# A four-layer model on eight cores: twenty-three products of zeros between TensorE's jobs, and new orders on all engines

## The chip, the cores and the metric

The kernel runs on all 8 cores of one Trainium2 chip. Each core computes one batch element by itself, and no core waits for another. The time is the device time of the slowest core in microseconds (us). Of three runs of the kernel before, the median is 471.03 us (467.25 to 480.92).

## The reference

A batch element is 256 tokens by 512 channels, all in float32, and four layers follow one another:

```python
x = _L0_xattn_ref(x, ctx_2048, ...)          # RWKV-6 block: recurrence over 256 steps, then a gated MLP
x = _L1_xattn_ref(ctx_2048, x, mask, ...)    # 16-head cross attention of x over (ctx, x), then an MLP 512-2048-512
x = _L2_xattn_ref(x, ctx_2048, ...)          # a second RWKV-6 block
x = _L3_xattn_ref(x, ctx_2048, ...)          # one-head cross attention over ctx, 256 keys
```

A recurrent block normalises x, mixes each token with the one before it by five data-dependent mixtures (v, k, w, r, g), multiplies each mixture by its matrix, and runs for 32 heads of 16 channels

```python
def step(s, rkvw):
    a = k_t[..., :, None] * v_t[..., None, :]
    out = jnp.einsum('bhi,bhij->bhj', r_t, u * a + s)
    s = a + w_t[..., :, None] * s
    return (s, out)
```

after which the heads are normalised, gated, multiplied by Wo and added to x; then come a second layer norm, two products (`wfk`, `wfr`), a third (`wfv`) and the residual.

## The kernel before

**What sets the order.** Each engine works through a list of words written out by hand: `TENSOR_ORDER`, `SCALAR_ORDER`, `VECTOR_ORDER`, `GPSIMD_ORDER`, `SYNC_ORDER`. A word such as `pv.0` is a job (name and index); each list has three parts: layer 0 with the attention layer, an empty one, and layer 2 with the last layer (called layer 1 in the code and below: the second recurrence). An engine never takes a job out of its list's order, so a job that waits holds all that stand behind it. Between engines, semaphores say what is ready.

**Jobs of a recurrent block.** DVE takes the moments of x (`ma`) and normalises (`na`), TensorE (PE) transposes (`xt`), ACT writes channel-major rows, DVE makes the shifted input (`f`), PE multiplies (`w1`, lines 561 and 562), ACT takes the tanh, PE spreads it to five fields (`xf` for v, k, w, r; `xg` for g; line 546). DVE makes each field in two halves (`sv`, `sk`, ...: two instructions of line 1152 each), and DVE or POOL adds x (`av`, `ak`, ...: line 367). Then PE makes the products (line 516, eight of 128x256 per job): `pv`, `pk`, `pr`, `pg`, and by way of `pd1` and `pd2` the decay. A product of 128x128 by 128x256 in float32 is two PE instructions in the trace.

**The recurrence.** v goes to DRAM (`st`, line 415) and comes back spread over partitions (`ld`, line 426) into a ring of 5 tiles. For each of 16 tiles POOL multiplies by k (`kv`, line 1047), DVE scans (`scan`, line 1162, 2.28 us) and multiplies by r (`rs`, line 1170, 1.2 us), and PE sums over the heads' channels (`red`, line 660); when `red` is done the ring tile is free, and the load that is five tiles on may go. ACT copies the decay for each group of four tiles (`wrep`, line 815). At the end DVE reads the sums (`o`), ACT squares (`sq`), PE averages over heads (`ot`, line 594), and `oa`, `gn` and `wo` (line 600) follow, with moments, `yt`, and the products `fk` (line 609), `fr` (617) and `fv` (523).

**Jobs on the context.** `guest.0` to `guest.11` are products of other layers (eight or four instructions' worth, lines 516 and 523) that need nothing of the recurrence; they are put where PE has room, all into bank 7, and ACT reads them.

**The attention.** `lv`, `lk`, `lq` are products in two halves each; for each of 16 steps PE makes scores of two heads (`sc`, line 697, 32 rows of the array), DVE adds the mask and takes the maximum (line 1243), ACT takes the exponential (925), PE transposes (`tp`, line 706, eight of 128x128), ACT and DVE read the transposes, and four times PE multiplies by the values (`va`, line 719). Then `lo`, `nt`, `hd` (eight jobs of line 516) and `m2` (line 765).

**Banks.** `bank_plan` gives every PE job its PSUM banks and the semaphore that says that the bank's last user has been read; `claim` waits for it.

Of the kernel before, what the change touches and what calls it, by code (L numbers as in the profile page):

```python
# [13 lines left out]
P = 128  # L14
E = 512
NC = E // P
T = 256
# [44 lines left out]
TENSOR_ORDER = (  # L62
# [9 lines left out]
)  # L72
SCALAR_ORDER = (
# [9 lines left out]
)  # L83
VECTOR_ORDER = (
# [10 lines left out]
)  # L95
GPSIMD_ORDER = (
    "powa.0-1 cen.0 av.1 ak.1 ak.0 aw.1 aw.0 ar.0 ag.0-1 ar.1 kv.0-13 oa.0 kv.14-15 gn.0 powb.0-1 lr.0-1 rms ",
    " ",
    "powa.0 cen.1 powa.1 av.1 aw.1 ak.0 aw.0 ak.1 ag.0 ar.1 ar.0 kv.0-4 ag.1 kv.5-15 oa.0 gn.0 powb.0-1 ",
)  # L100
SYNC_ORDER = (
    "st.0 w.0 ld.0-3 st.1 ld.4-7 w.1 ld.8-14 w.2 ld.15 w.3 w.6 w.5 w.4 w.7 w.13 ",
    " ",
    "w.12 w.9 w.8 w.10 w.14 w.18 w.16 w.11 w.15 w.20 w.19 w.21 w.17 w.26 w.22 w.24 w.29-30 w.27 st.0 ld.0-5 st.1 "
    "ld.6-15 w.23 w.28 w.25 ",
)
REGION = 21504
# [11 lines left out]
TENSOR_WORDS = [(0 if name == "guest" else part // 2, name, i) for part in range(3) for name, i in words(TENSOR_ORDER[part])]  # L119
# [9 lines left out]
def fixed_banks(name, i):  # L129
# [11 lines left out]
    if name == "guest":  # L141
        return (7,)
# [36 lines left out]
def bank_plan():  # L179

    plan, last, turn = {}, {}, 0
    for word in TENSOR_WORDS:
        layer, name, i = word
        if name in ROTATING:
            banks = tuple(DENSE_BANKS[(turn + k) % NDENSE] for k in range(ROTATING[name]))
            turn += ROTATING[name]
        else:
            banks = fixed_banks(name, i)
        plan[word] = banks, [released(*last[b], b) for b in banks if b in last]
        for b in banks:  # L190
            last[b] = word
# [7 lines left out]
def program(nc, t, out):  # L199
    v_rows = nc.dram_tensor("v_rows", [2, NC, P, T], F32, kind="Internal").ap()  # L200
    with ExitStack() as ctx:
# [9 lines left out]
        s |= sem("ones", "ready", "s0_in", "edge", "stats1", "moments1", "rstd1", "normed1", "stats2", "moments2", "rstd2",  # L211
# [34 lines left out]
        nhalf = sb("nhalf", [P, 1])  # L246
        x = sb("x", [P, TT, E])
# [135 lines left out]
        with nc.Block() as block:  # L383
# [111 lines left out]
            def _(pe):  # L495
# [186 lines left out]

                def scores(layer, n):
# [85 lines left out]
                for layer, name, i in TENSOR_WORDS:  # L769
                    if name == "red":  # L770
                        reduce_states(layer, i)
                    elif name == "guest":
                        guest(layer, i)
                    elif name == "sc":
# [507 lines left out]

# [139 lines left out]
```

## Time and profile before

The profiled execution is of the slowest core, core 7.

| | |
|---|---|
| median of three runs | 471.03 us |
| the profiled execution, its own time | 473.45 us |
| its span (first to last instruction of core 7) | 471.7 us |
| spans of the eight cores | 459.0 to 471.7 us |
| busy: PE, DVE, POOL, ACT | 403.4, 231.0, 128.9, 127.1 us |
| mean granted TensorE clock, by core | 0.865 to 0.880 |

PE is busy most of the span, though it is not the limit everywhere: in the two recurrences DVE is nearly always busy, and PE waits between its jobs. The row PEclk of the page is the clock granted to TensorE in tenths of the full one; a matmul takes longer in proportion when it is lower. In the chain of waits the first column is the start, the second the duration, and `x16` counts instructions and weight loads together.

### The profile page before, as it was taken

Reading aid. Unit: us, or ns where it says so; the run is one execution under the profiler, and the core shown is the slowest. Engines: PE = TensorE matmul, PEld = TensorE weight load, DVE = VectorE, ACT = ScalarE, POOL = GpSimd, SP = SyncE. Lnnn points to the kernel's source line nnn. Section 1 sums busy time; section 2 is a strip of 40 time slices with the busy share of each in tenths; the row PEclk is TensorE's granted clock in tenths of the full one; section 3 lists DMA queues with packets and bytes.
Section 4 is the critical chain, followed back from the end, with each engine's and each line's share of the span. In section 5 each row is a group of like instructions: output and inputs, shape, how many; then the busy total and the mean of one; then the engine's idle time right before and its main releaser. Section 6 shows DMA issues by size and latency. Waiting matters only on the chain.

```text
span 471.7 us, 4572 instructions; the slowest of 8 cores (459.0 to 471.7 us)
## 1 busy us (share of the span) xinstructions
PE 403.4 (86%) x1702; PEld 248.0 (53%) x1702; DVE 231.0 (49%) x351; ACT 127.1 (27%) x272; POOL 128.9 (27%) x112
## 2 busy tenths in 40 slices
PE   2879699796699898999999999996896868876995
PEld 1367376532374465565575887442575545333643
DVE  3770998886521204536621000125619989946022
ACT  2003223213220114547733323001031223321212
POOL 1364967831000300000001000030539664901000
PEclk9979978687778787578999999997899799798899
DMA  8907687668392008200002274007065482900001
GB/s 204 306 9 187 168 213 188 176 179 288 95 346 89 0 0 271 86 1 1 1 1 76 103 267 165 13 0 264 6 153 140 114 217 58 321 23 0 0 0 46
DMA packets 25461, 56.31 MB, mean 119 GB/s; under 512 B 1728, under 2 KB 3136, under 8 KB 25440
## 3 DMA queue, kind: packets, MB, share of 16 engines
q1 hardware_dynamic: 25440, 56.03, 40.3%
q8 instruction: 14, 0.23, 0.2%
q14 instruction: 7, 0.06, 0.0%
HBM read 54.45 MB, written 1.57 MB: 119 GB/s over the span
## 4 chain that ended last, share of the span: by engine, by line
PE 65%; DVE 14%; issue 7%; DMA 6%; POOL 4%; ACT 2%; SPq 0%; POOLq 0%; DVEq 0%; ACTq 0%
PE banks L516 21%; PE banks L523 9%; PE banks L765 6%; DVE region L1162 5%; PE banks L706 4%; PE banks L697 4%; DMA region<-v_rows 4%; PE banks L609 4%; PE banks L617 3%; DVE region L1170 3%; POOL region L1047 2%; PE banks L660 2%; PE banks L719 2%; PE banks L561 2%; DMA small<-in_small 1%
## 5 line engine op out<-in xcount | busy, mean ns | idle before, releaser
L516 PE MATMUL banks<-region,slot 128*128 128x256 f32 x384 | 93.6, 405 | 3.7 <-DVE region L367 2.2
L516 PEld LDWEIGHTS banks<-region,slot 128*128 128x128 f32 x384 | 77.1, 204 | 20.1 <-issue 8.8
L1162 DVE TENSOR_TENSOR_SCAN region<-banks,region 128x1024 f32<-128x1024 f32 x32 | 72.2, 2277 | 10.8 <-POOL region L1047 6.9
L1047 POOL TENSOR_TENSOR region<-region 128x1020 f32<-128x1020 f32 x32 | 75.1, 2346 | 0.0
L1243 DVE CUSTOM_DVE_ANT_0 region<-banks,maskb 128x512 f32<-128x512 f32 x32 | 20.8, 687 | 40.5 <-PE banks L697 33.5
L660 PE MATMUL banks<-region,small 128*32 128x256 f32 x256 | 22.5, 452 | 20.1 <-DVE region L1170 20.0
L1170 DVE TENSOR_TENSOR region<-region,banks 128x1024 f32<-128x1024 f32 x32 | 37.6, 1203 | 0.1
L1030 POOL TENSOR_TENSOR lnbuf<-lnbuf,nhalf 128x1 f32<-128x1 f32 x8 | 5.1, 637 | 95.4 <-DVE lnbuf L1127 95.4
L516 PE MATMUL banks<-ctxT,slot 128*128 128x256 f32 x96 | 26.2, 433 | 2.1 <-ACT qT L916 2.1
L1280 DVE TENSOR_TENSOR x<-xn,banks 128x512 f32<-128x512 f32 x2 | 1.4, 690 | 53.8 <-PE banks L765 53.8
L765 PE MATMUL banks<-slot,region 128*128 128x512 f32 x64 | 27.6, 592 | 0.0
L367 POOL TENSOR_TENSOR region<-region 128x512 f32<-128x512 f32 x18 | 21.6, 1230 | 20.1 <-DVE region L1152 20.1
L1061 POOL TENSOR_SCALAR lsmall<-lsmall 128x2 f32<-128x2 f32 x1 | 0.2, 191 | 96.1 <-ACT region L949 96.1
L516 PEld LDWEIGHTS banks<-ctxT,slot 128*128 128x128 f32 x96 | 20.5, 219 | 8.3 <-ACT qT L916 2.9
L925 ACT ACTIVATE region<-region,lsmall 128x512 f32<-128x512 f32 x32 | 22.7, 712 | 7.8 <-DVE lsmall L1247 7.8
L660 PEld LDWEIGHTS banks<-region,small 128*32 128x32 f32 x256 | 6.3, 117 | 34.2 <-DVE region L1170 26.2
L706 PEld LDWEIGHTS banks<-small,region 128*128 128x128 f32 x128 | 17.1, 164 | 13.7 <-issue 10.0
L1152 DVE SCALAR_TENSOR_TENSOR region<-banks,small,region 128x256 f32<-128x256 f32 x40 | 16.2, 474 | 14.1 <-PE banks L546 14.1
L523 PE MATMUL banks<-slot,region 128*128 128x512 f32 x48 | 22.6, 628 | 0.0
L697 PE MATMUL banks<-lkT,qT 32*128 32x512 f32 x64 | 21.3, 817 | 1.5 <-DVE lsmall L1243 1.5
L609 PE MATMUL banks<-region,slot 128*128 128x256 f32 x64 | 19.9, 486 | 2.7 <-DVE region L1141 2.7
L706 PE MATMUL banks<-small,region 128*128 128x128 f32 x128 | 21.6, 324 | 0.6 <-issue 0.6
(150 smaller groups left out, 523.1 us busy)
## 6 DMA issues: line engine op xcount, KB each, us to landing
region<-v_rows SPq DMA_DIRECT2D x32, 512.0 KB, 6.5
slot<-in_l_w SPq DMA_DIRECT2D x8, 1024.0 KB, 9.2
slot<-in_r_wv SPq DMA_DIRECT2D x2, 1024.0 KB, 8.9
slot<-in_r_wk SPq DMA_DIRECT2D x2, 1024.0 KB, 8.6
slot<-in_r_wr SPq DMA_DIRECT2D x2, 1024.0 KB, 10.1
slot<-in_r_wg SPq DMA_DIRECT2D x2, 1024.0 KB, 14.6
slot<-in_r_wo SPq DMA_DIRECT2D x2, 1024.0 KB, 11.0
slot<-in_r_wfv SPq DMA_DIRECT2D x2, 1024.0 KB, 13.3
```

Source lines behind the costliest of these rows:

```text
L367: engine.tensor_tensor(v, v, ext[:, pair(p), 1:T + 1], ALU.add).then_inc(s[f"mixed_{f}{p}"], 1)
L516: i = pe.matmul(dst[:, o * T:(o + 1) * T], w[:, c, (2 * p + o) * P:(2 * p + o + 1) * P], v[:, c, :], start=(c == 0), stop=(c == NC - 1))
L523: i = pe.matmul(dst, v[:, c, span(h)], w[:, c, :], start=(c == 0), stop=(c == NC - 1))
L609: i = pe.matmul(d[q][:, o * T:o * T + T], w[:, c, (2 * q + o) * P:(2 * q + o + 1) * P], key_in[:, c, :], start=(c == 0), stop=(c == NC - 1))
L660: i = pe.matmul(O[32 * q:32 * q + 32, c % 2 * T:c % 2 * T + T], red[:, a, :], ring[n % RING][:, q, :], start=(a == 0), stop=(a == QUADS - 1))
L697: pe.matmul(d[k], qT[rows, c, tt * P:(tt + 1) * P], lkT[rows, c, :], start=True, stop=True).then_inc(s["l_scores"], 1)
L706: x_ = pe.transpose(d[k][:, kt * P:(kt + 1) * P], source[:, kt * P:(kt + 1) * P], ident)
L765: k = pe.matmul(b, hidden[:, c, span(tt)], slots[W2_SLOTS[c // 4]][:, c % 4, :], start=(c == 0), stop=(c == NF - 1))
L925: act.activation(p_, p_, ACT.Exp, bias=lsmall[:, 8 + 4 * tt + at:9 + 4 * tt + at], scale=1.0 / DH, accum_out=lsmall[:, 24 + tt * NH + h:25 ...
L1047: pool.tensor_tensor(tile[:, :, 1:T], tile[:, :, 1:T], kT[:, c:c + 1, 0:T - 1].broadcast_to([P, 4, T - 1]), ALU.mult).then_inc(s["kv"], 1)
L1162: dve.tensor_tensor_scan(states, wrep, states, 0.0, ALU.mult, ALU.add).then_inc(s["scanned"], 1)
L1170: dve.tensor_tensor(tile, tile, two(r_now)[:, c % 2:c % 2 + 1, :].broadcast_to([P, 4, T]), ALU.mult).then_inc(s["rs"], 1)
```

## The change

**New jobs.** A tile `zeros` (128x256) is set to zero by DVE at the start, and a job `warm` multiplies its first 128 columns by the whole of it into bank 7: one product of 128x256, which nobody reads. It waits until the last real user of bank 7 has been read, and no later job waits for it. Twenty-three such jobs stand in PE's list: four after `xf.0-1` and one after `pd1.0` in layer 0, three late in its recurrence, four after `m2.0-1`, two after `xt.0-1` of layer 1, four in its recurrence, and five in the last layer. All else that is computed stays.

**New orders.** All five lists are rewritten. `REGION` shrinks by 512 columns that were unused.

```diff
 TENSOR_ORDER = (
-    "xt.0-1 w1 xf.0-1 xg.0-1 pv.0 pk.0 pd1.0 pd2.0 pr.0 pv.1 pd2.1 pg.0 red.0-2 pk.1 red.3 pr.1 cf.0 red.4-5 pg.1 "
+    "xt.0-1 w1 xf.0-1 warm.0-3 pv.0 pd1.0 warm.4 xg.0-1 pk.0 pd2.0 pr.0 pv.1 red.0 pg.0 red.1 pk.1 red.2 pg.1 red.3 "
...
-REGION = 21504
+REGION = 20992
...
-TENSOR_WORDS = [(0 if name == "guest" else part // 2, name, i) for part in range(3) for name, i in words(TENSOR_ORDER[part])]
+TENSOR_WORDS = [(0 if name in ("guest", "warm") else part // 2, name, i) for part in range(3) for name, i in words(TENSOR_ORDER[part])]
...
-    if name == "guest":
+    if name in ("guest", "warm"):
         return (7,)
...
-        for b in banks:
-            last[b] = word
+        if name != "warm":
+            for b in banks:
+                last[b] = word
...
+        zeros = sb("zeros", [P, T])
...
+                def keep_running(layer, i):
+
+                    b, = claim(layer, "warm", i)
+                    if i == 0:
+                        pe.wait_ge(s["zeros"], 1)
+                    pe.matmul(b[:, 0:T], zeros[:, 0:P], zeros[:, :], start=True, stop=True)
+
...
+                    elif name == "warm":
+                        keep_running(layer, i)
...
+                dve.memset(zeros[:, :], 0.0).then_inc(s["zeros"], 1)
                 dve.memset(nhalf[:, :], -0.5).then_inc(s["ones"], 1)
```

**DVE at the start of layer 0,** before: twelve half fields (six fields' halves), then the sum for v.

```order
L1117 TENSOR_SCALAR region<-region 128x512
L1152 SCALAR_TENSOR_TENSOR region<-banks,small,region 128x256 x12
L367 TENSOR_TENSOR region<-region 128x512
L1102 TENSOR_REDUCE s0_mean<-small 128x4
L1104 TENSOR_SCALAR s0_mean<-s0_mean 128x4
L1106 TENSOR_TENSOR small<-small,s0_mean 128x64
L1098 TENSOR_SCALAR sameu<-small 128x128 x4
L1099 TENSOR_SCALAR gn<-small 128x8
L1152 SCALAR_TENSOR_TENSOR region<-banks,small,region 128x256 x8
```

And now (line 1152 is 1165 here, 367 is 371):

```order
L1130 TENSOR_SCALAR region<-region 128x512
L1165 SCALAR_TENSOR_TENSOR region<-banks,small,region 128x256 x6
L371 TENSOR_TENSOR region<-region 128x512
L1165 SCALAR_TENSOR_TENSOR region<-banks,small,region 128x256 x14
L1115 TENSOR_REDUCE s0_mean<-small 128x4
L1117 TENSOR_SCALAR s0_mean<-s0_mean 128x4
L1119 TENSOR_TENSOR small<-small,s0_mean 128x64
L1111 TENSOR_SCALAR sameu<-small 128x128 x4
L1112 TENSOR_SCALAR gn<-small 128x8
```

The sum for v, for which PE's `pv.0` waits, stands six instructions earlier. On PE at the same place four products of zeros now stand ahead of `pv.0`, and the jobs of the field g have moved behind it.

**PE from `wo` to `fk` of layer 1,** before: the last context products (`guest.10-11`, slot6), `cf.1`, four reductions, then `ot`, `wo`, `yt`, `fk`.

```order
L660 MATMUL banks<-region,small 32x256 x12
L523 MATMUL banks<-slot6,qT 128x512 x8
L591 MATMUL banks<-region,sameu 128x256 x2
L660 MATMUL banks<-region,small 32x256 x16
L594 MATMUL banks<-region,small 128x512
L600 MATMUL banks<-slot1,region 128x512 x8
L530 MATMUL banks<-small,xn 128x128 x8
L609 MATMUL banks<-region,slot8 128x256 x16
```

And now (660 is 664, 523 is 527, 594 is 598, 600 is 604, 530 is 534, 609 is 613):

```order
L527 MATMUL banks<-slot6,qT 128x512 x4
L664 MATMUL banks<-region,small 32x256 x12
L692 MATMUL banks<-zeros 128x256
L664 MATMUL banks<-region,small 32x256 x4
L692 MATMUL banks<-zeros 128x256
L598 MATMUL banks<-region,small 128x512
L604 MATMUL banks<-slot1,region 128x512 x8
L527 MATMUL banks<-slot6,qT 128x512 x4
L534 MATMUL banks<-small,xn 128x128 x8
L613 MATMUL banks<-region,slot8 128x256 x16
```

`guest.11` has moved out of the recurrence to the place between `wo` and `yt`, and in layer 0 `guest.3` has made the same move. Single zeros stand around the last reduction.

**PE at the start of the attention,** before: `lk`, `lq`, `lv.1`, the first scores, then scores and transposes in turn, with `lk.1` (slot5) in the middle of them.

```order
L516 MATMUL banks<-xT,slot3 128x256 x8
L523 MATMUL banks<-slot6,xT 128x512 x4
L697 MATMUL banks<-lkT,qT 128x512 x2
L516 MATMUL banks<-xT,slot3 128x256 x8
L697 MATMUL banks<-lkT,qT 128x512 x6
L706 MATMUL banks<-small,region 128x128 x8
L697 MATMUL banks<-lkT,qT 128x512 x2
L706 MATMUL banks<-small,region 128x128 x8
L697 MATMUL banks<-lkT,qT 128x512 x2
L706 MATMUL banks<-small,region 128x128 x8
L697 MATMUL banks<-lkT,qT 128x512 x2
L516 MATMUL banks<-xT,slot5 128x256 x8
```

And now (697 is 708, 706 is 717):

```order
L520 MATMUL banks<-xT,slot3 128x256 x8
L520 MATMUL banks<-xT,slot5 128x256 x8
L708 MATMUL banks<-lkT,qT 128x512 x4
L520 MATMUL banks<-xT,slot3 128x256 x8
L708 MATMUL banks<-lkT,qT 128x512 x2
L717 MATMUL banks<-small,region 128x128 x8
L708 MATMUL banks<-lkT,qT 128x512 x2
L527 MATMUL banks<-slot6,xT 128x512 x4
L708 MATMUL banks<-lkT,qT 128x512 x2
L717 MATMUL banks<-small,region 128x128 x16
L708 MATMUL banks<-lkT,qT 128x512 x2
```

`lk.1` stands ahead of the scores, `lq.1` and `lv.1` among the first of them; from `lv.1` on no product of the full array stands between scores and transposes until `guest.4`, which now comes after `tp.13`.

## Rows read from the trace of the kernel before

**Rows 1.** The page, busy time and the granted clock in 40 slices.
```profile
PE 403.4 (86%) x1702; PEld 248.0 (53%) x1702; DVE 231.0 (49%) x351; ACT 127.1 (27%) x272; POOL 128.9 (27%) x112
...
PEclk9979978687778787578999999997899799798899
```

**Rows 2.** Busy time by stretch, core 7; the seventh column is the granted clock.
```profile
core 7: us, PE busy (x) PEld busy (x) DVE busy (x) ACT busy (x) POOL busy (x), PEclk, DMA share, GB/s
...
26.10:32.90 6.80, 5.57 (x13) 4.54 (x14) 6.13 (x17) 0.00 (x0) 3.22 (x4) 0.50 0.01 2
...
186.50:198.40 11.90, 11.90 (x38) 6.22 (x36) 6.04 (x20) 7.22 (x20) 0.00 (x0) 0.50 0.42 158
198.40:203.60 5.20, 5.20 (x14) 4.20 (x13) 2.07 (x6) 0.67 (x2) 0.00 (x0) 0.50 0.00 0
203.60:229.00 25.40, 25.40 (x171) 14.21 (x171) 15.62 (x44) 17.29 (x44) 0.00 (x0) 0.81 0.00 1
...
260.00:318.00 58.00, 58.00 (x208) 38.98 (x206) 5.40 (x7) 10.05 (x25) 4.33 (x2) 1.00 0.30 108
318.40:323.00 4.60, 1.28 (x8) 0.84 (x8) 2.76 (x7) 0.77 (x3) 0.78 (x1) 1.00 0.45 93
323.00:329.90 6.90, 5.88 (x12) 2.05 (x12) 3.30 (x8) 1.26 (x3) 0.00 (x0) 0.51 1.03 382
...
427.70:432.30 4.60, 1.28 (x8) 0.85 (x8) 2.83 (x7) 0.83 (x3) 0.78 (x1) 1.00 0.00 0
432.30:439.10 6.80, 5.85 (x14) 4.71 (x15) 4.82 (x12) 1.20 (x3) 0.00 (x0) 0.50 0.00 0
...
457.00:468.00 11.00, 8.51 (x37) 5.40 (x34) 4.04 (x11) 2.99 (x8) 0.00 (x0) 1.00 0.06 21
```

**Rows 3.** The same view of core 3, from the first scores to the last transposes.
```profile
181.00:226.00 45.00, 44.59 (x285) 25.76 (x282) 29.07 (x86) 30.90 (x79) 0.00 (x0) 0.81 0.10 35
```

**Rows 4.** Timeline of core 7, start of layer 0: the half fields on DVE.
```profile
20.73 4.79 DVE L1152 SCALAR_TENSOR_TENSOR region<-banks,small,region 128x256 f32<-128x256 f32 x12 [3.25 <-PE banks L546]
```

**Rows 5.** The chain that ended last, core 7, outside the attention.
```profile
27.33 6.45 PE banks L516 x16
...
37.57 7.45 DMA region<-v_rows
...
128.80 9.85 PE banks L609 x32
...
237.39 3.46 PE banks L516 x16
...
324.02 1.19 PE banks L561 x2
...
330.24 0.63 PE banks L561 x2
...
433.25 10.02 PE banks L609 x32
443.27 6.87 PE banks L617 x16
```

**Rows 6.** The same chain in the attention.
```profile
188.67 2.01 PE banks L697 x4
190.67 1.90 PE banks L706 x8
...
206.14 1.21 PE banks L706 x8
207.35 1.27 PE banks L697 x4
```

**Rows 7.** Timeline of core 7: waits on PE and DVE (in brackets the idle time before).
```profile
94.61 4.47 DVE L1162 TENSOR_TENSOR_SCAN region<-banks,region 128x1024 f32<-128x1024 f32 x2 [2.04 <-ACT banks L815]
...
185.37 1.40 PE L697 MATMUL banks<-lkT,qT 32*128 32x512 f32 x4 [1.47 <-DVE lsmall L1243]
...
385.02 2.29 DVE L1162 TENSOR_TENSOR_SCAN region<-banks,region 128x1024 f32<-128x1024 f32 x1 [2.33 <-POOL region L1047]
...
414.73 1.93 PE L660 MATMUL banks<-region,small 128*32 128x256 f32 x32
```

More of the change, by code:

```diff
@@ L62 @@
 TENSOR_ORDER = (
[9 rows of a table removed]
[11 rows of a table added]
 )
 SCALAR_ORDER = (
[9 rows of a table removed]
[9 rows of a table added]
 )
 VECTOR_ORDER = (
[10 rows of a table removed]
[10 rows of a table added]
 )
 GPSIMD_ORDER = (
-    "powa.0-1 cen.0 av.1 ak.1 ak.0 aw.1 aw.0 ar.0 ag.0-1 ar.1 kv.0-13 oa.0 kv.14-15 gn.0 powb.0-1 lr.0-1 rms ",
+    "powa.0-1 cen.0 av.1 aw.0-1 ak.1 ak.0 ar.0-1 ag.1 ag.0 kv.0-11 oa.0 kv.12-15 gn.0 powb.0-1 lr.0-1 rms ",
     " ",
-    "powa.0 cen.1 powa.1 av.1 aw.1 ak.0 aw.0 ak.1 ag.0 ar.1 ar.0 kv.0-4 ag.1 kv.5-15 oa.0 gn.0 powb.0-1 ",
+    "powa.0 cen.1 powa.1 av.1 ak.0-1 aw.0 ar.1 aw.1 ar.0 kv.0-6 ag.1 kv.7 ag.0 kv.8-15 oa.0 gn.0 powb.0-1 ",
 )
 SYNC_ORDER = (
-    "st.0 w.0 ld.0-3 st.1 ld.4-7 w.1 ld.8-14 w.2 ld.15 w.3 w.6 w.5 w.4 w.7 w.13 ",
+    "st.0 ld.0-2 w.0 ld.3 st.1 ld.4-7 w.1 ld.8-12 w.2 ld.13-15 w.3 w.6 w.4-5 w.13 w.9 w.7 w.11 ",
     " ",
-    "w.12 w.9 w.8 w.10 w.14 w.18 w.16 w.11 w.15 w.20 w.19 w.21 w.17 w.26 w.22 w.24 w.29-30 w.27 st.0 ld.0-5 st.1 "
-    "ld.6-15 w.23 w.28 w.25 ",
+    "w.10 w.19 w.16 w.14-15 w.17 w.8 w.25 w.20 w.12 w.18 w.23 w.21-22 w.26 w.24 w.27 w.29-30 st.0 ld.0-3 st.1 ld.4-12 "
+    "w.28 ld.13-15 ",
 )
-REGION = 21504
+REGION = 20992
 def words(text):
@@ L210, in program @@
         s |= sem(*[f"w{i}" for i in range(SLOTS)])
-        s |= sem("ones", "ready", "s0_in", "edge", "stats1", "moments1", "rstd1", "normed1", "stats2", "moments2", "rstd2",
+        s |= sem("ones", "zeros", "ready", "s0_in", "edge", "stats1", "moments1", "rstd1", "normed1", "stats2", "moments2", "rstd2",
                  "normed2", "ext1", "ext2", "sx1", "sx2", "mix0", "mix_k", "mix_r", "tanh_a", "tanh_b", "tanh_d")
```

50 rows, old and new, of tables (SCALAR_ORDER, TENSOR_ORDER, VECTOR_ORDER) are left out of this document.

## The prediction

> **What bounds the kernel now.** I read the page first. PE is busy 403.4 of 471.7 us, and the granted clock is rarely full [rows 1]. A low clock makes PE's jobs longer without showing as idle time, so the next view is busy time by stretch beside the clock [rows 2]. Three levels appear. At 0.50 (1.2 GHz) core 7 stands several times, mostly after PE has had little to do: from 318.4 to 323.0 PE is busy 1.28 of 4.60 us, and then the clock is 0.51 over 6.9 us; from 427.7 to 432.3 it is busy 1.28 of 4.60 us, and then 0.50 for 6.8 us. 26.1 to 32.9 is such a stretch too. In the attention the clock reads 0.50 for 17.1 us, 186.5 to 203.6, although PE is busy all of it; it comes back after `lk.1`, eight products of the full array, has run from 198.4 on. At 0.81 the core stands from 203.6 to 229.0, with PE busy throughout, and at 1.00 (2.4 GHz) from 260 to 318, also busy throughout [rows 2]. Third, the chain of waits says whose time counts: PE's jobs outside the recurrences, DVE's scans and the reloads of v inside them [rows 5 to 7].
>
> **The price of one job of zeros.** Eight products of 128x256 take 3.46 us at 1.00 [rows 5], so one takes 0.43 us, 0.53 at 0.81 and 0.87 at 0.50: 23 of them are 9.9 us at full clock. It costs only where PE would otherwise have started something. Most of them stand before a job that waits for another engine.
>
> **Front of layer 0.** v's sum moves ahead of six of twelve half fields on DVE: 4.79 / 12 x 6 = 2.4 us earlier for `pv.0` [rows 4]. `pv.0` itself took 6.45 us in the 0.50 stretch against 3.46 for the same work at 1.00 [rows 5]; four zeros (1.7 us) now fill the gap ahead of it, and I take it that the clock holds: 3.0 us. They wait for the reader of k's second half, the first field on DVE, so they are done before v is ready. v is then stored and reloaded (7.45 us for the first load [rows 5]), and the scans begin 5.4 us sooner. The jobs of g and `pd1` now stand ahead of `pk.0`, which leaves k ready when it was, still ahead of the v that now binds: v came in at 37.57 + 7.45 = 45.0 and comes in at about 39.6. The context's load, as large as one of v's, also moves from ahead of the first four of these behind three; a fifth of 7.45, 1.5 us, is the most that can bring, and I count nothing for it. **-5.4.**
>
> **Recurrence of layer 0.** 16 scans and 16 products with r fill DVE. It waits 2.04 us for a copy of the decay, which on ACT stood behind `guest.1` [rows 7]; the new list puts it ahead. Against that DVE's `pg.1` now stands between two scans and may wait for PE, and `guest.2` stands ahead of the last two reductions. `guest.3` leaves. I set the sum at **0**, between -2.0 and +4.3 (one product job of 3.46 / 0.81 in the way [rows 5]).
>
> **`wo` to `fk`, layer 0.** `guest.3` (half of 6.87 us [rows 5] at 0.81, so 4.2 us) fills the pause of the layer norm, and PE reaches the transposes about 1.1 us late. `fk` took 9.85 us; as `fr` with the same columns takes 6.87 at 1.00, it would take 8.5 at 0.81 [rows 5]: 1.4 saved. **-0.3.**
>
> **Attention.** `lq.1` and `lv.1` now stand where PE waited 1.47 us for the first maxima [rows 7], and full products stand before, between and after the first three scores. I take it that the clock doesn't fall there, as on core 3, which stays at 0.81 from 181 to 226 [rows 3]. 17.1 us at 0.50 would be 17.1 x 0.50 / 0.81 = 10.6 at 0.81: 6.5 saved. That holds if PE stays the bound; the 1.47 us I leave for the low end. **-6.5.** From `m2` back to `lo` nothing changes: `hd` and `m2` run at 1.00, PE-bound.
>
> **Front of layer 1.** Four zeros behind `m2` and two behind `xt` go into the gap of 318.4 to 323.0. `w1` runs mostly at half clock: its instructions of line 561 take 1.19 us where the last take 0.63 [rows 5]. Over the stretch of 323.0 to 329.9 PE is busy 5.88 us at 0.51 [rows 2], which at 1.00 would be 3.0: 2.9, less 0.3 that I keep for DVE, which feeds it piece by piece. **-2.6.** The gap ahead of `pv.0` in this layer has no zeros, and I take nothing there.
>
> **Recurrence of layer 1.** DVE waited 2.33 us for POOL, whose tile had come late because `red.3` stood behind `guest.8` on PE [rows 7]; now it stands ahead. **-2.0**, between 0 and -2.3.
>
> **Tail of layer 1.** `guest.11` no longer stands ahead of the last four reductions (1.93 us for 32 instructions [rows 7]); three of the four jobs are then done before: 1.4, of which I count 1.2. `fk` took 10.02 us; at 1.00 it is the 6.87 of `fr` [rows 5]: 3.1. `guest.11` fills the pause, 3.4 of 4.6 us, and holds `yt` up by 0.2. **-4.1.**
>
> **Last layer.** It is never below 1.00, so its five zeros (2.2 us) can only cost; PE has 2.5 us free there [rows 2], in pieces. **+0.3**, at most 2.2.
>
> **Sum.** -5.4 + 0 - 0.3 - 6.5 - 2.6 - 2.0 - 4.1 + 0.3 = -20.6, against the profiled execution's 473.45: 452.9. The median of the three runs is 2.4 lower, 471.03; that goes to the low end. I forecast **453**. Of the 20.6 us, 16.6 are clock (3.0 + 1.4 + 6.5 + 2.6 + 3.1), but only 5.6 of these (3.0 + 2.6) hang on zeros; real products hold the rest.
>
> A rule of the Trainium skill bears on the 0.81. First the row: with PE busy 58.00 of 58.00 us the clock reads 1.00 from 260 to 318, after 0.81 up to 229 [rows 2]. "TensorE: Matmul & The Clock Gate", Part 1, says that a limiter of peak current brings a whole die to 13/16 once three of its cores run dense matmuls, and holds it while the load lasts. By that, the densest stretch would be at 0.81 already, which the trace contradicts.
>
> **The rivals.**
>
> *Zeros don't hold the clock (0.12).* The rows show only that little work is followed by 0.50; a product of zeros is not in them. Then 3.0 and 2.6 fall away, and the context products still fill the pauses of the layer norms: 453 + 5.6 = 459, with 0.50 again after 26 and 323.
>
> *The new lists wait in the recurrences (0.16).* Each reload must follow its reduction, and every PE job placed between two of them delays it: a job of eight products takes 4.3 us at 0.81. For it: `pg.0`, `pk.1`, `pg.1`, `cf.0`, `pr.1` now stand between the first five reductions, and `pg.1` on DVE waits for PE. Against it: the ring is five tiles deep, which is 17 us of DVE. If two such waits come in full and the 2.0 isn't saved, 453 + 8.6 + 2.0 = 464.
>
> *The clock falls in the attention and stays down (0.09): slower.* In the rows it came back only after `lk.1`, and `lk.1` now stands ahead; between 186.5 and 198.4 scores and transposes alone, PE busy 11.90 of 11.90 us, left it at 0.50 [rows 2]. If PE waits among the first scores after `lv.1`, nothing lifts it until `guest.4`. A step of scores and transposes takes 2.01 + 1.90 at 0.50 against 1.27 + 1.21 at 0.81 [rows 6]: 1.43 more, 20 us over the 14 steps up to `tp.13`; values and `guest.4` at half clock add some 5. 453 + 25 = 478, slower than before. That is 1.8 us a step, so it decides once 0.50 covers more than 10 of the 14 (18 us); with fewer, the gains elsewhere outweigh it. Against it: from 203.6 to 229.0 the same mix kept 0.81 [rows 2], as on core 3 [rows 3], and the wait of 1.47 us that went before the fall is filled.
> A sentence of the skill speaks for this rival: the same page, Part 4, has it that a transpose doesn't count as work for the clock gate in the way that a matmul does. The trace has both sides: half clock through a mix that is half transposes, and 0.81 through the same mix.
>
> *The 0.81 lasts longer (0.05).* PE has less idle time, on all cores at once. If 260 to 318 ran at 0.81 too, 58 x (1 / 0.8125 - 1) = 13.4 us more: 466. The trace of before gives no reason for its end near 229.
>
> **How the numbers follow.** The main case has 0.58, and in it 445 to 460: the low end takes off the 2.0 of layer 0's recurrence, the 1.5 of the attention's wait, the context's 1.5 and the median's 2.4; the high end adds the 4.3 and 1.9 more for the last layer. The range of 445 to 469 takes in the first, second and fourth rival and leaves out the slow attention and the tails. A measurement of this kernel tells 2% from no change, that is under 461.6 or over 480.5. Faster: nearly all of the main case, the zeros that don't hold in most of theirs, a third of the second rival, 0.72. Slower: a third of the slow attention and mishaps that add up, 0.06. Within 2%: 0.22.
>
> **What would show it.** In the changed profile: 0.50 gone after 26, 323 and 432 (the last two some 17 and 20 us earlier); `pv.0` near 3.5 us and the first load of v landed near 39.6; clock 0.81 or 1.00 and PE busy from the first scores to `tp.13`; `fk` of layer 1 near 6.9 us; no wait of POOL for v behind `guest.8`. I am wrong if 0.50 stands in the attention for longer than 17 us, if the DVE waits in either recurrence add to more than 5 us, or if the slowest core is slow for a load of v that came late.

## The result

| us | before | changed |
|---|---|---|
| median of all runs beside each other | 475.98 (467.25 to 482.08) | 465.92 (434.01 to 491.0) |
| the runs that the ratio counts | 467.25, 471.03 | 434.01, 436.23 |
| profiled execution, span of its slowest core | 471.7 | 460.4 |

The ratio is **0.9275**, 95% interval 0.9085 to 0.9465: faster, by 34.0 us (435.1 against 469.1). I had forecast 20.6 us less, 453, with 445 as the low end; both runs that count lie below it. The comparison leaves out runs in which one die is slower than the other; a run with 0.81 on all cores, as the profiled one of before, passes it.

The changed kernel's profiled execution is useful because its cores differ. Their span and mean granted clock:

```profile
core 0: 439.3 us, clock 0.939
core 1: 433.7 us, clock 0.941
core 2: 459.6 us, clock 0.863
core 3: 460.4 us, clock 0.862
core 4: 433.9 us, clock 0.956
core 5: 426.7 us, clock 0.972
core 6: 443.9 us, clock 0.910
core 7: 445.9 us, clock 0.911
```

The same program takes 427 to 460 us on eight cores, and the clocks go in pairs: 0-1, 2-3, 4-5, 6-7. The page of its slowest core, 3, beside [rows 1]:

```profile
PE 416.0 (90%) x1748; PEld 256.0 (56%) x1748; DVE 233.9 (51%) x352; ACT 127.6 (28%) x272; POOL 128.5 (28%) x112
...
PEclk9998886788888788999999999999888777788887
```

PEclk shows two stretches of 7 and 8. In the trace cores 2 and 3 are at 0.81 from 30 to 188 and again from 321 to 459; 6 and 7 from 29 to 188; 0 and 1 from 351 to the end; 4 and 5 never. Core 7, which was at 0.81 in both kernels until some time in the attention, answers [rows 2]. Busy time by stretch, the seventh column is the granted clock:

```profile
core 7: us, PE busy (x) PEld busy (x) DVE busy (x) ACT busy (x) POOL busy (x), PEclk, DMA share, GB/s
24.50:27.90 3.40, 3.37 (x16) 2.96 (x16) 2.68 (x7) 0.00 (x0) 2.36 (x3) 1.00 0.01 5
171.10:188.00 16.90, 16.69 (x64) 8.82 (x64) 7.93 (x27) 9.13 (x23) 0.00 (x0) 0.81 0.50 130
188.00:223.00 35.00, 34.14 (x266) 20.97 (x268) 25.79 (x71) 25.82 (x65) 0.00 (x0) 1.00 0.37 118
...
301.00:306.60 5.60, 3.84 (x20) 2.63 (x18) 3.73 (x9) 1.74 (x5) 0.78 (x1) 1.00 0.51 136
306.60:312.00 5.40, 4.79 (x20) 1.80 (x20) 2.37 (x6) 0.85 (x3) 0.00 (x0) 1.00 0.92 291
...
410.00:417.00 7.00, 6.72 (x31) 5.95 (x32) 4.18 (x11) 0.52 (x2) 0.00 (x0) 1.00 0.01 2
```

Every stretch of 0.50 that the forecast wanted gone is gone: ahead of v, in the attention, behind `m2`, and behind `wo` of layer 1. Some in the recurrences remain. The chain of waits of core 7 (start, us, what; `x16` is sixteen matmul instructions, two to a product) has the jobs of [rows 5]:

```profile
24.53 3.69 PE banks L520 x16
...
125.54 8.66 PE banks L613 x32
...
410.28 7.14 PE banks L613 x32
417.42 6.87 PE banks L621 x16
```

`pv.0` takes 3.69 us instead of 6.45, `fk` 8.66 instead of 9.85 (at 0.81) and 7.14 instead of 10.02. Core 7 ends at 445.9 instead of 471.7. So the steps happened; what has to be explained is the rest.

### The profile page after: what moved, and what is told of

Read it like the earlier page. It is cut to its first block, busy times and chain, and to the rows that moved or that the text cites. A ratio compares the mean times of both kernels' runs of the same rounds, so it can differ in the third digit from the quotient of the medians.

```text
span 460.4 us, 4665 instructions; the slowest of 8 cores (426.7 to 460.4 us)
## 1 busy us (share of the span) xinstructions
PE 416.0 (90%) x1748; PEld 256.0 (56%) x1748; DVE 233.9 (51%) x352; ACT 127.6 (28%) x272; POOL 128.5 (28%) x112
## 4 chain that ended last, share of the span: by engine, by line
PE 67%; DVE 15%; DMA 7%; POOL 5%; issue 3%; ACT 2%; SPq 1%; DVEq 0%; ACTq 0%
PE banks L520 21%; PE banks L527 9%; DVE region L1175 6%; DMA region<-v_rows 6%; PE banks L776 6%; PE banks L613 4%; PE banks L621 4%; PE banks L717 3%; POOL region L1060 3%; PE banks L708 3%; PE banks L604 3%; DVE region L1183 3%; DVE region L1165 2%; PE banks L730 2%; PE banks L550 1%
## 5 line engine op out<-in xcount | busy, mean ns | idle before, releaser
L520 PE MATMUL banks<-region,slot 128*128 128x256 f32 x384 | 98.3, 419 | 3.4 <-POOL region L371 3.4
L520 PEld LDWEIGHTS banks<-region,slot 128*128 128x128 f32 x384 | 79.9, 211 | 21.2 <-issue 8.7
L664 PE MATMUL banks<-region,small 128*32 128x256 f32 x256 | 24.2, 469 | 10.2 <-DVE region L1183 10.2
L776 PE MATMUL banks<-slot,region 128*128 128x512 f32 x64 | 27.6, 592 | 0.0
L527 PE MATMUL banks<-slot,region 128*128 128x512 f32 x48 | 24.2, 663 | 0.0
L1217 DVE SCALAR_TENSOR_TENSOR region<-region,banks 128x512 f32<-128x512 f32 x4 | 2.8, 688 | 39.9 <-PE banks L527 39.9
L776 PEld LDWEIGHTS banks<-slot,region 128*128 128x128 f32 x64 | 12.2, 190 | 14.9 <-issue 14.6
L717 PEld LDWEIGHTS banks<-small,region 128*128 128x128 f32 x128 | 14.2, 143 | 11.0 <-issue 5.8
L613 PE MATMUL banks<-region,slot 128*128 128x256 f32 x64 | 17.3, 439 | 2.6 <-DVE region L1154 2.6
## 6 DMA issues: line engine op xcount, KB each, us to landing
slot<-in_l_w SPq DMA_DIRECT2D x8, 1024.0 KB, 12.7
```

What stands on the lines that cost most here:

```text
L520: i = pe.matmul(dst[:, o * T:(o + 1) * T], w[:, c, (2 * p + o) * P:(2 * p + o + 1) * P], v[:, c, :], start=(c == 0), stop=(c == NC - 1))
L527: i = pe.matmul(dst, v[:, c, span(h)], w[:, c, :], start=(c == 0), stop=(c == NC - 1))
L613: i = pe.matmul(d[q][:, o * T:o * T + T], w[:, c, (2 * q + o) * P:(2 * q + o + 1) * P], key_in[:, c, :], start=(c == 0), stop=(c == NC - 1))
L664: i = pe.matmul(O[32 * q:32 * q + 32, c % 2 * T:c % 2 * T + T], red[:, a, :], ring[n % RING][:, q, :], start=(a == 0), stop=(a == QUADS - 1))
L717: x_ = pe.transpose(d[k][:, kt * P:(kt + 1) * P], source[:, kt * P:(kt + 1) * P], ident)
L776: k = pe.matmul(b, hidden[:, c, span(tt)], slots[W2_SLOTS[c // 4]][:, c % 4, :], start=(c == 0), stop=(c == NF - 1))
```

## The experiments

**How they are read.** The mean clocks fall into two groups, both cores of a pair nearly always into the same. I call a pair *clean* if both its cores are in the upper group (the kernel before: 0.903 and more; the changed one: 0.955 and more, its other pairs' lower core at 0.941 and less; in every other kernel the groups are at least 0.025 apart), and *at 0.81* otherwise, and give the median, over the clean pairs of all runs, of the pair's longer span. That leaves the 0.81 out of every comparison. Kernels of one group ran on one chip with the kernel before; there were four chips.

**First group: zeros or orders.** `e1`: the 23 `warm` words deleted. `e2`: old lists, with them.

```diff
-    "xt.0-1 w1 xf.0-1 xg.0-1 pv.0 pk.0 pd1.0 pd2.0 ...
+    "xt.0-1 w1 xf.0-1 warm.0-3 xg.0-1 pv.0 pk.0 pd1.0 warm.4 pd2.0 ...
```

`e3`: the tile filled with data.

```diff
-                dve.memset(zeros[:, :], 0.0).then_inc(s["zeros"], 1)
...
+                dve.wait_ge(s["x_in0"], 16)
+                dve.tensor_copy(zeros[:, :], x[:, 0, 0:T]).then_inc(s["zeros"], 1)
```

`a1`: the changed kernel again. Expected, in this order:

> The changed kernel's five lists without any of the 23 products of zeros. Theory A (the orders carry the gain, the zeros only 5.6 us of it, and the missing 10 to 20 us of 0.81 clock have nothing to do with zeros): about 5 to 6 us above the changed kernel's fastest runs, 440 to 443 us; 0.50 again at about 26 and after the end of m2 in layer 1; almost no 0.81. Theory B (the zeros keep the chip from entering the 0.81 level, by holding the clock where it would otherwise fall and come back): 0.81 again from about 36 or 67 until about 200 or later on most cores, and 450 to 460 us.

> The old orders with the 23 products of zeros placed where the changed kernel has them. Theory A: only the gaps at 26 and 318 hold their clock, some 5 us less than before (465 to 468), 0.50 in the attention stays, 0.81 up to about 200 to 229 stays. Theory B: the 0.81 level goes too, 445 to 457 us. The attention's 17 us at 0.50 stay in both theories, since no zeros stand there.

> The changed kernel, but the tile that warm multiplies holds the first 256 columns of x instead of zeros: the same products, now of real data. If the clock follows what the array is fed with (a product of zeros draws little current): more 0.81 and 5 to 15 us slower than the changed kernel. If only the fact that products run counts: same time as the changed kernel within 1%.

> The changed kernel again, on the same chip as the three others, to have its fast time and its clocks beside them: 434 to 437 us in its fast runs, all cores at a mean clock of 0.95 or more, 0.81 absent or short. If the level of 0.81 comes and goes by chance in this kernel, its runs spread over 434 to 470 with mean clocks from 0.86 to 0.98.

| chip of this group | clean pairs, us | pairs at 0.81 |
|---|---|---|
| before | 453.4 | 24 of 72 |
| e1, orders only | 435.6 | 11 of 32 |
| e2, zeros only | 451.4 | 17 of 56 |
| e3, data for zeros | 430.8 | 9 of 28 |
| a1, changed | 431.1 | 9 of 28 |

The orders bring 17.8 us, the zeros 4.5 on top of them (forecast: 5.6) and 2.0 on the old lists. The 0.81 comes in about a third of the pairs whatever the kernel, and with data in place of zeros as often. Four runs of before had no pair at 0.81: 454.77 to 459.65. Theory B falls. `e2`'s ratio to before is 0.9986 (0.9847 to 1.0124).

That 0.81 isn't tied to what PE does is seen in `e1`, core 7, which leaves it in the middle of the dense MLP:

```profile
230.00:283.80 53.80, 53.80 (x194) 42.12 (x194) 2.33 (x5) 11.50 (x30) 1.25 (x3) 0.81 0.44 137
284.30:311.00 26.70, 26.70 (x65) 12.06 (x64) 6.25 (x12) 2.12 (x3) 4.34 (x2) 1.00 0.21 69
```

**Second group: the attention, and which zeros.** `x1` puts the changed PE, ACT and DVE lists from `lxt` to `m2` into the kernel before, `x2` puts the old ones into the changed kernel:

```diff
-    ... lk.0 lq.0 lk.1 sc.0-1 lq.1 sc.2 tp.0 sc.3 lv.1 sc.4 tp.1-2 ...
+    ... lk.0 lq.0 lv.1 sc.0 lq.1 sc.1-3 tp.0 sc.4 tp.1 sc.5 tp.2 sc.6 lk.1 ...
```

`x3` deletes `warm.5-7` and `warm.14-22`. `b1` is the kernel before.

> The kernel before once more, for a profile with some pairs of cores that never show 0.81 (in the profile shown, all eight had 138 to 162 us of it). Theory A (the level of 0.81 comes over a pair of cores by chance, whatever the kernel): the pairs without it span 446 to 458 us, those with it 463 to 472. Theory B (0.81 belongs to this kernel's old orders): all eight cores show it again.

> The kernel before with the attention of the changed one alone (from lxt to m2 on PE, ACT and DVE; no zeros). If real products among the first scores hold the clock there: 0.50 gone in the attention, and on cores without 0.81 6.5 to 9 us less than before, from the first scores to m2 about 99 us where e1 and the changed kernel have 98 to 100. If the new attention needs the fuller pipeline that the zeros and the other stages leave: no gain, 0.50 again for 14 to 17 us.

> The changed kernel with the attention of before (PE, ACT and DVE from lxt on). If the order among the scores is what holds the clock: 0.50 back in the attention for 14 to 17 us, and 6.5 to 9 us more than the changed kernel on cores without 0.81 (438 to 441 instead of 431). If the fall came from elsewhere (the clock level with which the cores enter the attention): no 0.50 there, and the same time as the changed kernel.

> The changed kernel without the twelve products of zeros that stand late in the two recurrences and in the last layer; the eleven ahead of pv.0, behind pd1.0, behind m2 and behind xt of layer 1 stay. If only gaps ahead of PE-bound work matter: the same time as the changed kernel within 1 us on cores without 0.81, and the stretch from the last context step to the end 0 to 2 us shorter. If the single zeros between late reductions hold the clock for wo and ot: ot, wo at half clock again and 1 to 3 us more.

| chip of this group | clean pairs, us | pairs at 0.81 |
|---|---|---|
| before, with b1 | 453.4 | 42 of 48 |
| x1, attention only | 445.9 | 20 of 24 |
| x2, attention undone | 439.6 | 10 of 24 |
| x3, eleven zeros | 432.1 | 8 of 24 |

Alone, the attention's order brings 7.5 us (four clean pairs against six of before); taken out of the changed kernel it costs 8.5 against 431.1, from the first group's chip, or 7.6 to 9.3 against 432.0 and 430.3 from the two others. In `x2` the fall is back on five of the eight cores, on a clean core (2) too, 1.5 us of waiting ahead of it. Timeline of PE, the bracket is the idle time before and who ended it:

```profile
165.58 1.13 PE L687 MATMUL banks<-lkT,qT 32*128 32x512 f32 x4 [1.48 <-DVE lsmall L1235]
166.64 1.13 PE L696 MATMUL banks<-small,region 128*128 128x128 f32 x8
167.70 2.07 PE L687 MATMUL banks<-lkT,qT 32*128 32x512 f32 x4
169.70 1.97 PE L696 MATMUL banks<-small,region 128*128 128x128 f32 x8
```

and its stretches:

```profile
168.00:181.00 13.00, 13.00 (x36) 7.20 (x35) 6.75 (x21) 6.74 (x18) 0.00 (x0) 0.50 0.84 277
181.00:205.00 24.00, 24.00 (x181) 13.69 (x180) 16.83 (x49) 17.81 (x45) 0.00 (x0) 1.00 0.31 88
```

That is the place and the wait of [rows 7]. The wait doesn't always bring the fall: the old order has it, 1.47 or 1.48 us, on all 48 profiled cores (before, `b1`, `e2`, `x2`, `y2`, `z2`), and 43 fell; core 3 of [rows 3] is one of the other five. The new order has no such wait, and none of its 112 profiled cores fell among scores and transposes. In `x1`, core 7, all stays at 0.81, with everything outside the attention as before:

```profile
170.00:185.00 15.00, 15.00 (x59) 9.32 (x58) 6.37 (x21) 7.79 (x21) 0.00 (x0) 0.81 0.00 1
185.00:198.00 13.00, 12.79 (x58) 6.61 (x56) 7.11 (x22) 7.55 (x20) 0.00 (x0) 0.82 0.58 147
```

Without 0.81, the first scores to `m2` take 107.0 or 108.6 us where the clock fell (20 cores), 100.5 where the old order kept it (two cores, `x2` 5 and `y2` 0), and 99.5 to 99.6 in the new order. So the fall costs 6.5 to 8.1 us and the rest of the old order 1.0. Both theories of `x1` and `x2` are told apart: it is the order among the scores. Whether the full products among them or the wait that they fill is what counts wasn't tried. `x3` shows that twelve of the zeros bring nothing that can be measured (432.1; the changed kernel has 430.3 to 432.0 on the other chips). `b1` had all pairs at 0.81 again; on this chip, unlike the first, the old lists had it far more often than the new. `x3`'s ratio came out as 0.9157, the largest gain measured, for a kernel no faster than the changed one: no run of before on this chip was free of 0.81.

**Third group: layer 0, and `guest.11`.** `y1`: the changed kernel with all five old lists up to the attention (SP's with two later loads added). `y2`: the kernel before with the changed ones there, without zeros. `x4`:

```diff
-    ... guest.10 red.12-14 warm.16 red.15 warm.17 ot.1 wo.0-1 guest.11 yt.0-1 ...
+    ... guest.10 red.12-14 warm.16-17 guest.11 red.15 ot.1 wo.0-1 yt.0-1 ...
```

> The changed kernel with layer 0 up to the attention as it was before (all five queues, none of the eight zeros there). Two chips so far: on one, pairs of cores showed the level of 0.81 in 38 of 44 cases with the old kernel and in 18 of 48 with kernels that have the new layer 0; on the other in about a third with every kernel. Theory A (0.81 depends on the chip alone): pairs here as often at 0.81 as the changed kernel's. Theory C (the old layer 0, in which the clock falls at 57 and comes back at 63, brings 0.81 a few us later): as often as in the kernel before, clearly more often than in the changed kernel. On pairs without it, 5 to 6 us more than the changed kernel (436 to 437 against 431).

> The kernel before with layer 0 up to the attention of the changed one, without zeros. Theory A: pairs at 0.81 as often as the kernel before has them on this chip. Theory C: as seldom as the changed kernel. On pairs without 0.81, 4 to 5 us less than before's 453.

> The changed kernel with guest.11 back in the recurrence of layer 1, ahead of the last reduction, and nothing between wo and yt. If a real product in the pause of the layer norm is what keeps fk's clock: fk of layer 1 near 10 us instead of 6.9 to 7.1, 0.50 after wo, and 3 to 4 us more than the changed kernel on pairs without 0.81. If the pause is too short to matter: fk near 7 and the same time within 1 us.

> The changed kernel on the chip of the three others: 434 to 436 us where no pair is at 0.81, pairs without it at 429 to 433. Theory A: pairs at 0.81 as often as before has them on this chip. Theory C: less often, if before has them in most runs here.

| chip of this group | clean pairs, us | pairs at 0.81 |
|---|---|---|
| before | 454.6 | 10 of 44 |
| y1, layer 0 undone | 436.4 | 3 of 24 |
| y2, layer 0 only | 448.9 | 6 of 24 |
| x4, guest.11 back | 436.4 | 4 of 24 |
| a2, changed | 430.3 | 1 of 24 |

`a2` against before: **0.9456** (0.9425 to 0.9487), 433.0 to 434.54 where no pair is at 0.81, before 457.14 to 460.10. Layer 0 is worth 5.7 to 6.1 us. `guest.11` is worth 6.1, more than either expectation (0 to 1, or 3 to 4). In `x4`, core 0, 0.50 is back behind `wo`:

```profile
389.00:396.00 7.00, 4.14 (x11) 1.53 (x9) 4.40 (x10) 0.00 (x0) 1.33 (x2) 0.99 0.00 0
396.00:403.00 7.00, 5.94 (x17) 4.74 (x18) 5.00 (x13) 2.03 (x5) 0.00 (x0) 0.53 0.00 0
```

`fk` takes 9.13 us there, against 7.14 in `a2`. `fk` to the context's turn is 2.0 us longer (mean of clean cores 22.7 against 20.7); the other 4.0 are in the recurrence (first to last reduction 55.7 against 51.7), where `guest.11` stands ahead of `red.15`.

**Fourth group: does the new layer 0 keep 0.81 away?** `z2`: the old lists with `warm.0-2`, `warm.3-4` and `warm.5-6` ahead of the first three reductions. `v1`: `x3`'s zeros, and three more, `lxt.0 warm.13-15 lxt.1`; on ACT `guest.3` moves ahead of `lxt`.

> The kernel before with seven products of zeros ahead of the first three reductions of layer 0, where PE waits for DVE and then runs pk.1 at 0.50 (57 to 63). Theory C (0.81 follows the return from that 0.50): 0.50 at 57 gone, and pairs at 0.81 less often than in before on this chip. Theory A (chip and chance): as often as before. On pairs without 0.81 the same time as before within 1 us, since DVE sets the pace there.

> The changed kernel with the old layer 0 again, on another chip. On pairs without 0.81 436 to 437 us, 5 to 6 more than the changed kernel. Theory A: pairs at 0.81 as often as in the changed kernel; theory C: more often.

> The version with eleven zeros, and three more between lxt.0 and lxt.1, where some cores show 0.50 from 141 to 147 after a wait of 2.1 us. Where that 0.50 stood, lxt to the first scores should take 17.1 instead of 18.8 us; on pairs without 0.81 429.5 to 431, that is 0 to 1.5 us less than the changed kernel. If the three zeros delay lxt.1: up to 0.7 us more.

> The changed kernel on the chip of the three others: 433 to 436 us where no pair is at 0.81; its share of pairs at 0.81 is the yardstick for the other three.

| chip of this group | clean pairs, us | pairs at 0.81 |
|---|---|---|
| before | 454.2 | 13 of 44 |
| z2, zeros in the old gap | 452.5 | 18 of 32 |
| y1 again | 438.4 | 13 of 32 |
| v1, zeros before the attention | 431.8 | 9 of 24 |
| a3, changed | 432.0 | 7 of 28 |

In `b1`, core 1, the clock falls at 55 and 0.81 follows soon after its return:

```profile
55.00:62.00 7.00, 6.55 (x27) 4.03 (x28) 7.00 (x6) 1.12 (x2) 4.65 (x5) 0.51 0.72 191
62.00:69.00 7.00, 7.00 (x47) 5.13 (x49) 7.00 (x5) 2.19 (x5) 4.10 (x3) 1.00 0.78 238
69.00:82.00 13.00, 11.19 (x64) 7.46 (x56) 11.60 (x10) 5.48 (x9) 9.79 (x8) 0.82 0.63 166
```

In `z2`, core 0, the fall is gone and 0.81 comes at 63 all the same:

```profile
57.00:63.00 6.00, 6.00 (x38) 4.09 (x37) 6.00 (x5) 2.31 (x5) 4.36 (x3) 0.99 0.90 208
63.00:83.00 20.00, 16.83 (x92) 11.48 (x90) 19.17 (x15) 6.48 (x12) 15.04 (x14) 0.81 0.78 192
```

So theory C's mechanism falls (18 of 32 pairs at 0.81 against 13 of 44); the clean time is 1.7 us less, a little more than either theory had. `y1` costs 6.4 here. `v1` removes the short 0.50 at 141 on the cores that had it, and doesn't move the slowest core: no version found beats the changed kernel.

**Fifth group: how layer 0's front divides.** `x5` moves `av.0` behind `sk.0` (twelve half fields ahead of v's sum), `x6` deletes `warm.0-4`.

> The changed kernel with v's sum on DVE back behind six more half fields (12 instead of 6 ahead of it). By the forecast's term pv.0 starts 2.4 us later, and the zeros, which were done before, leave a gap: if that gap is long enough for the clock to fall, pv.0 and the jobs behind it run at 0.50 and the first reduction comes 5 us later; if the zeros hold it, 2.4. On pairs without 0.81: 433.5 to 436 instead of 431.

> The changed kernel without the four zeros ahead of pv.0 and the one behind pd1.0. By the forecast 3.0 us more. By the kernels without any zeros (from v's product to the first reduction 22.5 us against 21.3 to 21.6 with them) 0.5 to 1.5 us more: 431.5 to 433 on pairs without 0.81, with 0.50 at 24 to 31 on most cores.

On this chip before had clean pairs at 454.2 (22 of 44 at 0.81), `x5` 432.9 (7 of 32), `x6` 431.4 (7 of 24). Against the changed kernel's 431.1 on the same chip the sum's place is worth 1.8 of the forecast's 2.4, the five zeros 0.3 of its 3.0. Before moved from 453.4 to 454.2 between the two times on this chip, so less than 1 us isn't resolved. Why so little, though `pv.0` behaves as forecast: timelines, `x6`, core 1 (SPq is the queue that issues the transfers; line 419 stores v, 430 loads it),

```profile
24.39 6.05 PE L520 MATMUL banks<-region,slot 128*128 128x256 f32 x16 [4.37 <-POOL region L371]
...
31.09 1.77 SPq L419 DMA_DIRECT2D v_rows<-region  x4
...
34.22 2.02 SPq L430 DMA_DIRECT2D region<-v_rows  x3
...
40.81 0.19 POOL L1057 COPY region<-small 128x4 f32<-128x4 f32 x1 [3.27 <-DMA region<-v_rows]
```

and `a2`, core 2:

```profile
23.86 3.69 PE L520 MATMUL banks<-region,slot 128*128 128x256 f32 x16 [1.39 <-POOL region L371]
...
28.22 2.78 SPq L419 DMA_DIRECT2D v_rows<-region  x4
...
32.35 1.90 SPq L430 DMA_DIRECT2D region<-v_rows  x3
...
37.28 0.19 POOL L1057 COPY region<-small 128x4 f32<-128x4 f32 x1 [2.00 <-DMA region<-v_rows]
```

Single cores differ by 3 us in when the first tile is there (12.7 to 16.0 us after `pv.0`'s start with the zeros, 13.9 to 16.6 without), so I take means over the clean cores of `a1` to `a3` (20) and of `x6` (8), counted from `pv.0`'s start. With the zeros its product takes 3.7 us instead of 5.8, and the stores of v are issued 2.1 us sooner. But the first load follows 4.3 us behind them instead of 3.1, as in the rows, where the four stores take 2.78 us to issue instead of 1.77. So it goes out 1.0 us sooner, POOL takes up the first tile 0.9 sooner (14.4 against 15.3), and the last tile 0.5. Half of the gain is gone between store and load; why the earlier stores go out more slowly, the runs don't show.

## Why the prediction was wrong

**The step that failed is the sum's base, the 0.81 that it carried over.** I subtracted from the profiled execution's 473.45 and priced every job up to 229 in the changed kernel at 0.81, because [rows 2] and [rows 3] show it there. That level comes and goes from run to run, in both kernels. Without it, the kernel before takes 454.8 to 460.1 (eleven runs on three chips, mean 458.1), 15.4 us less than the run I started from. 458.1 - 20.6 = 437.5 would have been the forecast; the changed kernel without it takes 433.0 to 436.2. The 34.0 us of the result split into 23.0 that the change brings (458.1 - 435.1) and 11.0 in the two runs of before that the ratio counts (469.1 - 458.1). Their cores aren't on record, but none of the eleven runs without 0.81 took more than 460.1, so I put the 11.0 down to it. That both of these runs had it, and both of the changed kernel's (434.0 and 436.2, all pairs clean) had not, is luck. I had a rival in which 0.81 lasts longer and none in which it is absent. Nor did I ask why two pairs were at it from 36 and two from 67 in one and the same program.

The terms, as stretches between PE's jobs, means over clean cores (old from `y1`, `z2`, `y2` and, behind 229, from before itself; new from `a1` to `a3`):

| stretch | forecast | measured | |
|---|---|---|---|
| front and recurrence, layer 0 | -5.4 and 0 | -3.7 | 94.6 to 90.9 |
| last reduction to the attention | -0.3 | -2.3 | 40.0 to 37.7 |
| attention up to the MLP | -6.5 | -7.6 | 124.6 to 117.0 |
| `m2` to `pv.0`, layer 1 | -2.6 | -2.5 | 18.3 to 15.8 |
| recurrence, layer 1 | -2.0 - 1.2 | -3.0 | 79.2 to 76.2 |
| last reduction to `fk` | +0.2 | +0.3 | 16.7 to 17.0 |
| `fk` to the context's turn | -3.1 | -2.3 | 23.0 to 20.7 |
| last layer | +0.3 | +0.1 | 14.8 to 14.9 |
| sum | -20.6 | -21.0 | |

- **Front of layer 0: the right sum, by luck.** Scans begin at 41.5 instead of 47.0 (`y1`), 5.5 us sooner. v's sum brings its 2.4 (in `x5` they begin at 43.9). The zeros bring 1.0 and not 3.0 (`x6`, 42.5): I had let `pv.0`'s shorter time pass through store and load undiminished. Something that I had counted as nothing makes up for it: from `pv.0`'s start to the first tile the new lists without zeros (`e1`) take 15.7 us, the old ones 17.5. The context's load, now behind three of v's, may be it; it wasn't tried alone.
- **Recurrence of layer 0: not nothing.** First to last scan takes 57.1 us instead of 55.6. DVE is idle in it for 1.7 us, before 1.9, so the second rival's waits didn't come; DVE has more to do there, 55.4 us instead of 53.7, as `ruk.0` and `pg.1` (0.7 us each) now stand among the scans.
- **To the attention: too little.** I priced `fk` at 0.81, and took 1.1 us for `guest.3`. On clean cores `fk` takes 7.3 instead of 8.7 to 9.8 (`y1`, `z2`), and the guest in the pause costs nothing that can be seen.
- **Attention: the mechanism right, the size for 0.81.** 17.1 us at 0.50 are 8.6 saved at 1.00; measured alone 7.5 and 8.5. The new order keeps the clock up, as `x1` and `x2` show.
- **Layer 1's front: right.** Without zeros it is 18.3 again (`e1`), so these zeros do hold the clock, and the first rival fails there. 4.5 us hang on all zeros; 2.5 of them on these six.
- **Recurrence of layer 1 and its tail: right in sum.** Single cores take 76.8 to 82.8 us in the old recurrence and 74.1 to 80.2 in the new one, so only the means compare. In `x4` `guest.11` ahead of the last reduction alone costs 4.0 there, more than the whole 3.0; whether `red.3` ahead of `guest.8` brings its 2.0 wasn't tried alone.
- **`fk` of layer 1: too much.** I took core 7's 10.02, the longest of the eight cores of before; their mean is 9.5, and 7.1 of the changed kernel is 2.3 less.
- **Slow attention, 0.09:** no sign of it; no 0.50 among scores and transposes on any profiled core with the new order. A short one, 3 to 4 us, stands ahead of the scores on some.
- The slowest core gains 23.5 us (458.1 to 434.6, the median of twelve runs without 0.81), the mean core 21.0: fewer falls leave less spread. In one run of before without 0.81 the cores ended 445.8 to 456.2, in `a2` 425.0 to 431.2.

**What stays open.** With the old layer 0, pairs were at 0.81 in 182 of 420 cases, with the new in 88 of 316; within a group 62 of 72 against 18 of 48, 44 of 108 against 16 of 52, 22 of 44 against 14 of 56, 13 of 68 against 11 of 72, but 41 of 128 against 29 of 88. The pairs of one run aren't independent. The new layer 0 may make 0.81 rarer on some chips; I can't say so, and the mechanism I tried for it was not the one.

## What to carry to other kernels

Before you subtract from a profiled time, ask whether all of it is the kernel's: compare pairs of cores, and if no pair is clean, the base is unknown by as much as the level costs (here 18 us). Real products moved into pauses and among partial-row products and transposes went with a clock that stayed up, and cost nothing; zeros paid in one gap ahead of PE-bound work (2.5 us), and by no amount that could be measured in a stretch that another engine paces. And time won on one engine isn't yet won at the next: of 2.1 us on v's product 0.9 reached POOL. A row of one core is one draw: take the mean of the cores for a term. A job taken off the way of a late reduction can be worth more than the clock it keeps elsewhere.

## What the runs showed of the hardware

- **The level of 0.81 takes pairs of cores and mostly lasts the same time.** Where both its ends are seen it lasts 158 to 163 us: 30 to 188 (`after`), 67 to 229 (before), 124 to 284 (`e1`), 97 to 257 (`x5`), 80 to 238 (`x2`); only in `v1` two pairs showed it for 292 us on end. It can start at 15 or at 351 and come a second time in one run. It adds 18 us to a pair, in both kernels (453.4 to 471.4, 431.1 to 448.8). It ends with PE busy 100%, as `e1`'s rows show; and from 232 to 310 of the kernel before all eight cores are at 1.00 at once, with PE busy 76.6 to 77.9 of the 78 us. The Trainium skill, "TensorE: Matmul & The Clock Gate", Part 1, tells of a peak-current limiter that takes a whole die to 13/16 and holds while the load lasts. The level agrees (0.81); pairs that differ within a die (cores 0-1 and 2-3 above) and the end under full load don't.
- The same part of the Trainium skill says that all-zero operands don't trip that limiter. With data for zeros in 23 products 0.81 came as often, 9 of 28 and 9 of 28; these are few beside the kernel's real products, so the runs neither bear the sentence out nor contradict it.
- How often it comes depends on the chip: for the kernel before 10 of 44 pairs on one, 42 of 48 on another, 24 of 72 and 22 of 44 on one chip at two times.
- After a wait of 1.5 us, PE, busy throughout with scores (32 rows) and transposes, fell to 0.50 for 14 to 17 us on 43 of 48 cores, in `x2` as in [rows 2]. With full products among the first scores, and so without the wait, it did on none of 112.
